# Second mixture of experts: early stacks, four shared batches first, rows added by index to four planes

**Profile.** One profiled execution on the slowest core, in us unless ns is written; L12 is line 12 of the kernel. 1 busy time (PEld: TensorE's weight loads), 2 busy tenths in 40 slices (PEclk: granted clock), 3 DMA queues, 4 the chain that ended last, 5 costly groups with the idle time before them and its releaser, 6 DMA issues. The chain is left out here.

```text
span 1234.9 us, 23558 instructions
## 1 busy us (share of the span) xinstructions
PE 952.0 (77%) x6065; PEld 753.7 (61%) x6066; DVE 741.6 (60%) x2320; ACT 498.8 (40%) x1040; POOL 440.3 (36%) x537
## 2 busy tenths in 40 slices
PE   2948899898528999984845997888507999999883
PEld 2836677676314666663734775666306888888783
DVE  3556467665526666656937676776625666666564
ACT  1412344445203444431521654455205666666530
POOL 1030013332412443342212114244443666666633
PEclk9967899999658999996985999999758999999997
DMA  5887877885722333316749766573127666666154
GB/s 196 297 206 173 180 167 192 189 208 204 267 78 94 105 120 121 122 64 200 270 149 167 158 125 162 117 182 118 44 86 213 206 202 211 204 198 197 54 190 157
DMA packets 128853, 203.49 MB, mean 165 GB/s; under 512 B 15436, under 2 KB 93976, under 8 KB 125456
## 3 DMA queue, kind: packets, MB, share of 16 engines
q1 hardware_dynamic: 116464, 172.54, 50.8%
q0 software_dynamic: 10624, 27.80, 6.5%
q10 hardware_dynamic: 1696, 2.36, 0.6%
HBM read 109.98 MB, written 93.72 MB: 165 GB/s over the span
## 5 line engine op out<-in xcount | busy, mean ns | idle before, releaser
L900 DVE TENSOR_REDUCE neg_max<-ps_s 128x2 f32<-128x512 f32 x256 | 171.5, 686 | 91.8 <-PE ps_s L736 81.0
L1048 ACT ACTIVATE probs<-ps_p 128x512 f32<-128x512 f32 x256 | 150.6, 598 | 182.7 <-PE ps_p L764 178.3
L736 PE MATMUL ps_s<-k_stack,q_stack 65*128 65x256 f32 (+1 forms) x512 | 136.8, 366 | 33.2 <-DMA q_stack<-qd 21.0
L764 PE MATMUL ps_p<-q_stack,k_stack 128*128 128x256 f32 x512 | 126.6, 332 | 0.0
L736 PEld LDWEIGHTS ps_s<-k_stack,q_stack 65*128 65x128 f32 (+1 forms) x512 | 98.5, 215 | 44.6 <-issue 21.0
L2205 POOL DMA_INDIRECT expert_parts<-ye,sum_row x96 | 105.3, 1097 | 25.1 <-issue 25.1
L1508 POOL DMA_INDIRECT slots_in<-m_xn,slot x96 | 94.9, 989 | 33.6 <-issue 33.6
L764 PEld LDWEIGHTS ps_p<-q_stack,k_stack 128*128 128x128 f32 x512 | 100.0, 195 | 10.9
L1736 ACT ACTIVATE ht<-ps_m0ht,m_ln 128x128 f32<-128x128 f32 x160 | 60.2, 457 | 91.4 <-PE ps_m0ht L1707 91.4
L1699 PE MATMUL ps_m0h<-m_w,xgt 128*128 x160 | 81.0, 630 | 10.8 <-ACT xgt L1729 9.5
L1269 POOL TENSOR_TENSOR m_rstd<-m_var,minus_half 128x2 f32<-128x2 f32 x16 | 11.6, 724 | 206.6 <-DVE m_var L1263 198.6
(11 more groups left out here) (279 smaller groups left out, 2465.9 us busy)
## 6 DMA issues: line engine op xcount, KB each, us to landing
m_w<-in_m_w SPq DMA_DIRECT2D x96, 256.0 KB, 3.5
slots_in<-zero_row SPq DMA_DIRECT2D x8, 2176.0 KB, 10.2
k_stack<-kd SPq DMA_DIRECT2D x96, 128.0 KB, 4.5
q_stack<-qd SPq DMA_DIRECT2D x96, 128.0 KB, 6.1
slots_in<-zero_row SPq DMA_DIRECT2D x40, 272.0 KB, 2.7
xe<-slots_in SPq DMA_DIRECT2D x32, 272.0 KB, 2.6
kd<-k_parts SPq DMA_DIRECT2D x32, 256.0 KB, 2.7
vd<-v_ones SPq DMA_DIRECT2D x16, 512.0 KB, 3.7
```

The costliest lines, as they stand in the source:

```text
L736: last = nc.tensor.matmul(bank[:, qt], QS[u][0:rows, n, qt * P:(qt + 1) * P], KS[u][0:rows, n], start=not masked, stop=not masked or qt == ...
L764: last = nc.tensor.matmul(bank[:, kt], KS[u][:, h, kt * P:(kt + 1) * P], QS[u][:, h], start=in_rows and not masked, stop=not masked and in ...
L900: nc.vector.tensor_reduce(NMAX[u][:, :, n], ps_s[n % 2][:], AX.X, ALU.max, negate=True).then_inc(reduced, 1)
L1048: nc.scalar.activation(PT[:, h % NP], ps_p[h % 2][:], ACT.Exp).then_inc(probs_done, 1)
```

**Timings so far.**

| what | value |
|---|---|
| time, median of 3 runs | 1234.58 us (1233.1 to 1238.26) |
| profiled execution, its own time | 1236.7 us |
| span of its profile | 1234.9 us |
| busy: TensorE, VectorE, ScalarE, GpSimd | 952.0, 741.6, 498.8, 440.3 us |
| TensorE busy from 657 to 900 us (second attention) | 194.4 of 243 us |
| TensorE busy from 900 to 928 us | 0 |
| TensorE busy from 943 to 1165 us (experts), granted clock | 211.7 of 222 us, 1.00 |
| TensorE busy from 1213 to 1235 us | 4.3 of 22 us |
| in the chain, first up products of two experts in a row | 1057.77 and 1064.92 us |
| in the chain, down products of two shared batches in a row | 1193.70 and 1199.38 us |

**Task.**

```python
x = x + L0_xattn(layernorm(x), ctx);  x = x + L0_ffn(layernorm(x))      # 8 experts, 2 per token
x = x + L1_xattn(layernorm(x), ctx);  x = x + L1_ffn(layernorm(x))
# L1_ffn: 32 experts, 4 per token, at most cap = 320 tokens per expert
buf_tok = full(E * cap + 1, N).at[dest].set(tok)[:-1]                    # slots; an empty slot has token N
xe  = xp[buf_tok].reshape(E, cap, 256)
h   = silu(xe @ w1) * (xe @ w3)
out = (h @ w2) * buf_w.reshape(E, cap, 1)
y   = zeros((N + 1, 256)).at[buf_tok].add(out)[:N]
z   = silu(xf @ sw1) * (xf @ sw3) @ sw2                                  # shared expert, every token
return y + z
```

**Patch.** The stacks of the second attention's first batch get memory of their own; GpSimd sets them during `combine_first`, and SyncE loads them there. The tables of the first experts are laid out so that `experts_first` keeps its buffers below them, and its row number is read ahead of the waits of the load. In `experts_second` four of the eight shared batches run first and four last; the first four experts' weights and rows are requested ahead of the loop, and rows without the lag of one; the split of w1 goes from GpSimd to VectorE; output rows are added by index (`compute_op=ALU.add`) to four planes of 2048 rows (plane by parity of the expert and by half of the experts); from the middle of the loop on, the first two planes are loaded and added to x tile by tile; the last two are loaded at the end, with six buffers for three.

```diff
@@ attention(..., early=None)
-            for heads in (slice(0, HH), slice(HH, H)):
+            for heads in (() if early else (slice(0, HH), slice(HH, H))):
                 nc.gpsimd.memset(QS[0][:, heads].bitcast(fp32), 0.0).then_inc(q_rows_set, 1)
...
-            for part in (0, 1):
+            for part in (() if early else (0, 1)):
                 sp.wait_ge(q_rows_set, part + 1)
                 sp.wait_ge(k_rows_set, part + 1)
                 load(0, 0, part)
...
-            for heads in (slice(0, HH), slice(HH, H)):
+            for heads in (() if early else (slice(0, HH), slice(HH, H))):
                 nc.vector.memset(KS[0][:, heads].bitcast(fp32), 1.0).then_inc(k_rows_set, 1)
             nc.vector.memset(KS[1][:].bitcast(fp32), 1.0).then_inc(k_rows_set, 1)
@@ experts_first
             def load(j, u):
+                row = sp.value_load(ROW[0:1, bass.ds(j, 1)], min_val=0, max_val=E0 * N - P)
                 sp.wait_ge(x_turned, j + 1)
                 sp.wait_ge(row_made, j * 2 + 2)
-                row = sp.value_load(ROW[0:1, bass.ds(j, 1)], min_val=0, max_val=E0 * N - P)
@@ combine_first(p, c, early)
+                if s == LOAD_STACKS:
+                    sp.wait_ge(q_rows_set, 2)
+                    sp.wait_ge(k_rows_set, 2)
+                    sp.wait_ge(kv.stored[0], 2 * kv.STORES)
+                    sp.wait_ge(q.stored[0], 2 * 32)
+                    for part in (0, 1):
+                        load_stacks(sp, c, 1, k_stack, q_stack, 0, part, stacks_loaded[part])
...
+                if s < H:
+                    rows = slice(s, s + 1)
...
+                    ins = nc.gpsimd.memset(q_stack[:, rows].bitcast(fp32), 0.0)
...
+                    ins = nc.gpsimd.memset(k_stack[:, rows].bitcast(fp32), 1.0)
@@ experts_second, SyncE
-            in_steps(sp, E1, [(1, load_rows), (0, load_weights)], NB)
+            for u in range(NB):
+                load_weights(u, u)
+            for u in range(NB):
+                load_rows(u, u)
+            def load_early(t, u):
+                for v in range(NB):
+                    sp.wait_ge(row_sent[v], HALF1 // NB * ADDS)
+                sp.wait_ge(early_added, t + 1)
+                sp.dma_start(early[u], c["parts"][0:2 * N].rearrange("(k t p) d -> t p k d", k=2, p=P)[bass.ds(t, 1)]
+                             .rearrange("o p k d -> (o p) k d")).then_inc(early_loaded[u], 16)
+            in_steps(sp, E1, [(0, behind_first(load_weights)), (0, behind_first(load_rows))], NB, late=[(LOAD_LAG, NT, load_early)], late_from=LATE)
...
-                for k in range(K1):
-                    at = 1 + k * N + b * S
+                for k in (0, 1):
+                    at = (2 + k) * N + b * S
@@ experts_second, GpSimd
-            def split(e, u):
-                pool.wait_ge(w_high, e * 2 + 1)
-                nc.gpsimd.tensor_tensor(upw[1][u % 2][:, 0], w[u][:, 0], upw[0][u % 2][:, 0].bitcast(fp32), ALU.subtract)\
-                    .then_inc(w1_low, 1)
...
                     nc.gpsimd.indirect_dma_start(c["parts"], bass.IndirectOffsetOnAxis(ap=row[u][0:n, s:s + 1], axis=0),
-                                                 ys[u][0:n, s], None, bounds_check=ROWS1 - 1, oob_is_err=False)\
+                                                 ys[u][0:n, s], None, bounds_check=PLANES * N - 1, oob_is_err=False,
+                                                     compute_op=ALU.add)\
                         .then_inc(row_sent[u], 16)
-            in_steps(pool, E1, [(0, split), (3, add_rows)], NB, first=2)
+            in_steps(pool, E1, [(3, add_rows)], NB, first=2)
             for b in range(B):
-                pool.wait_ge(z_loaded[b], 16 * K1)
+                pool.wait_ge(z_loaded[b], 32)
                 z = Z[b % NZ]
-                for k in (0, 2):
-                    nc.gpsimd.tensor_tensor(z[:, k], z[:, k], z[:, k + 1], ALU.add).then_inc(z_paired, 1)
+                nc.gpsimd.tensor_tensor(z[:, 0], z[:, 0], z[:, 1], ALU.add).then_inc(z_paired, 1)
@@ experts_second, TensorE (ScalarE and VectorE in the same order)
+            pe.wait_ge(F.shared_low, 1)
+            shared(0, FIRST)
             in_steps(pe, E1, [(0, turn), (1, up), (2, down)], NB)
-            pe.wait_ge(F.shared_low, 1)
-            in_steps(pe, B, [...])
+            shared(E1 + FIRST, B - FIRST)
@@ experts_second, VectorE
             def split(e, u):
                 dve.wait_ge(w_high, e * 2 + 1)
+                nc.vector.tensor_tensor(upw[1][u % 2][:, 0], w[u][:, 0], upw[0][u % 2][:, 0].bitcast(fp32), ALU.subtract)\
+                    .then_inc(w1_low, 1)
                 nc.vector.tensor_tensor(upw[1][u % 2][:, 1], w[u][:, 1], upw[0][u % 2][:, 1].bitcast(fp32), ALU.subtract)\
                     .then_inc(w23_low, 1)
...
+            def add_early(t, u):
+                dve.wait_ge(early_loaded[u], use_of(t, u, NB) * 16 + 16)
...
+                nc.vector.tensor_tensor(early[u][:, 0], early[u][:, 0], early[u][:, 1], ALU.add).then_inc(early_first, 1)
+                dve.wait_ge(early_first, t + 1)
+                nc.vector.tensor_tensor(at, at, early[u][:, 0], ALU.add).then_inc(early_added, 1)
...
+            in_steps(dve, E1, [(0, low_x), (1, gate), (1, low_gated), (0, split), (1, weigh)], NB,
+                     late=[(ADD_LAG, NT, add_early)], late_from=LATE)
+            shared(E1 + FIRST, range(FIRST, B), add_chosen)
```

More of the change, by code:

```diff
@@ L45 @@
 NS = len(SLOT_TILES)
-SPARES = 4
-ROWS1 = 1 + K1 * N + SPARES * CAP
+PLANES = 4
+HALF1 = E1 // 2
 class Program:
@@ L516, in first_projections, with load_stacks, attention @@
     kv.psum.close()
-def attention(p, c, l, R, fill, F=None):
+def load_stacks(sp, c, l, k_stack, q_stack, b, part, loaded):
+    heads = slice(part * HM, (part + 1) * HM)
+    for name, buf, parts in (("kd", k_stack, (0, 1, 0)), ("qd", q_stack, (0, 0, 1))):
+        for row, hl in enumerate(parts):
+            src = c[f"{name}{l}"][hl, bass.ds(b, 1), part].rearrange("o (e h) t -> (o e) (h t)", h=HM)
+            sp.dma_start(buf[row * DH:(row + 1) * DH, heads].rearrange("e h t -> e (h t)").bitcast(fp32), src).then_inc(loaded, 16)
+def attention(p, c, l, R, fill, F=None, early=None):
     nc = p.nc
@@ L550, in attention @@
     OT = p.sb(f"attn_t{l}", [P, KT, S], fp32)
+    below_stacks = p.top
+    KS, QS = [None, None], [None, None]
+    for u in (1, 0):
+        if u == 0 and early:
+            KS[0], QS[0] = early
+        else:
+            KS[u], QS[u] = (p.sb(f"{n}_stack{l}{u}", [P, H, S], fp32r) for n in "kq")
+    if fill:
+        p.top = below_stacks
+        tables_over_stacks(p, c)
     p.top = start
-    if fill:
-        tables_over_stacks(p, c)
-        p.top = start
     psum = ExitStack()
@@ L659, in load @@
                     sp.wait_ge(shifted, (b - 2) * H + (part + 1) * HH)
[L660 to L665, removed]
+                load_stacks(sp, c, l, KS[u], QS[u], b, part, loaded[u][part])
             def load_v(b, u):
@@ L1074, in attention, with in_steps @@
     psum.close()
-def in_steps(engine, n, stages, unroll=2, first=1):
+def in_steps(engine, n, stages, unroll=2, first=1, late=(), late_from=0):
     most = max(lag for lag, _ in stages)
@@ L1082, in in_steps @@
     last = n // unroll
+    late_end = max([lag + m for lag, m, _ in late], default=0)
     def step(s, place):
@@ L1087, in step, with steps @@
                 f(s - lag, (place - lag) % unroll)
[L1089 to L1095, removed]
+        if not isinstance(s, int) and place >= unroll or isinstance(s, int):
+            for lag, m, f in late:
+                if not isinstance(s, int) or 0 <= s - lag < m:
+                    f(s - lag, (place - lag) % unroll)
+    def steps(a, b):
+        for s in range(a, b):
+            step(s, s % unroll)
+    steps(0, unroll * first)
+    if late:
+        middle = min(lag for lag, _, _ in late) // unroll
+        with engine.Fori(0, middle - first) as i:
+            for place in range(unroll):
+                step(i * unroll + unroll * first + place, place)
+        steps(unroll * middle, unroll * late_from)
+        with engine.Fori(0, last - late_from) as i:
+            for place in range(unroll):
+                step(i * unroll + unroll * late_from + place, place + unroll)
+    else:
+        with engine.Fori(0, last - first) as i:
+            for place in range(unroll):
+                step(i * unroll + unroll * first + place, place)
+    steps(unroll * last, max(n + most, late_end))
 def routing_constants(p, c):
@@ L1130, in _ @@
             nc.vector.tensor_copy(c["token"][:], c["token_i"][:, 0:NT]).then_inc(made, 1)
-            nc.vector.tensor_copy(c["spare"][:].rearrange("p u s -> p (u s)"), c["token_i"][:, NT:]).then_inc(made, 1)
+            nc.vector.tensor_copy(c["plane_row"][:], c["token_i"][:, NT:]).then_inc(made, 1)
             dve.wait_ge(made, 8)
-            nc.vector.tensor_scalar(c["choice_row"][:], c["count"][:, 0:K1].unsqueeze(1).broadcast_to([P, NS, K1]), float(N), None,
```

(143 more changed lines are left out.)

29 lines of the change are left out of this document (13 added, 16 removed).

**Predicted.** The prediction took a ring through VectorE's gating and w3 split to bound the second experts' loop. Its terms, 19.5 + 4 - 22.8 - 7 + 2 - 6, summed to -10 us, or 1224 us, range 1206 to 1244.

**Effect.** Run time stayed within half a per cent, down by 0.44%.

| what | before | after |
|---|---|---|
| time, median of 20 runs | 1234.07 us (1230.09 to 1238.26) | 1229.47 us (1223.51 to 1234.05) |
| ratio of the times, 95% interval | | 0.9956 [0.9943, 0.9969] |
| profiled execution, its own time; span | 1236.7; 1234.9 us | 1225.5; 1223.7 us |
| busy: TensorE, VectorE, ScalarE, GpSimd | 952.0, 741.6, 498.8, 440.3 us | 954.1, 753.4, 500.2, 446.0 us |

The kernel is 4.6 us faster; 10 were forecast. The profiled executions lie 11.2 us apart: the one of after is 4 us under its median, the one of before 2.6 over.

A forecast was written before the change was run, and what follows sets the result against it.

The forecast's parts named there:

- The ring: Second experts' loop: w1 split in VectorE's order ahead of the w3 split makes each of 32 experts 0.61 us longer, +19.5 us.
- Four shared batches ahead of the loop: Ahead of the second experts' loop: four batches at 5.69 us fit into most of TensorE's 28.8 us wait, +4 us.
- Four shared batches fewer at the end: Behind the second experts' loop: four shared batches are gone from the end, -22.8 us.
- The end behind the last shared addition: Kernel's end: loads fit under the shared batches, about 3.5 us of additions stay of 10.6 us, -7 us.
- Early additions left over: After the second experts' loop: some early additions are left over and cost +2 us.
- Early stacks: Second attention: the first reduction, until now behind loads of the stacks, starts 6 us earlier, -6 us.
- The strongest way to the other side: Second experts' loop: adding sends pace it at 9 us an expert instead of 7.8, about 1262 us; chance of slower 0.18.

**Why the direction was right and the size was off.**

The kernel became 0.4% faster (4.6 us), where 10 us were forecast. A gain of over 0.5% had been given a chance of 0.64, a time within 0.5% one of 0.18; the second came. That the direction came out owes part of it to luck: a gain of 4.4 us that the forecast did not know made up for terms that were too good.

**The main cause of so small a gain.** The other parts of the change are worth about 25 us, and one part takes some 20 of them back: the split of w1, moved from GpSimd into VectorE's order ahead of the split of w3. Gating, its low half, the splits and the next expert's up product form a ring, a chain of waits that closes once per expert, and one more operation in it makes each of 32 experts 0.6 us longer (7.18 to 7.78 us). Three runs show it: the split moved ahead of the gating on the same engine gives a ratio of 0.979 to the kernel before; the split left on GpSimd 0.981; the split alone moved in the old kernel 1.015. The whole change gives 0.9956.

**The ring, forecast +19.5 us: right.** The runs put it at 18 to 20 us. What the forecast took from the trace was the distance of two neighbouring splits, 0.61 us, not their duration of 0.69. The Trainium skill, "VectorE: DVE Perf Modes", section "The TRN2 errata", states 691 ns for an fp32 add of two tensors at 512 elements; the trace agrees on the single operation (0.69 us), and shows that in a row of them 0.61 us is what the path pays.

**Four shared batches ahead of the loop, forecast +4 us: right.** The first up product came 29.2 us after its block's start, before 24.6: 4.6 us. Of the 28.8 us that TensorE waited there before, 19.1 lay inside the block (909.37 to 928.47); four batches of 5.7 us are 3.7 more than that. The old wait varies: in the old kernel with the split alone moved the first up product came after 22.1 us.

**Four shared batches fewer at the end, forecast -22.8: a little too small.** From the first shared product behind the loop to the last shared addition it took 49.4 us before and 25.1 after: -24.3.

**The end behind the last shared addition, forecast -7: this step failed.** The forecast took 10.6 us for it, from 1216.34 to the last chosen addition at 1226.95, and said that the loads would fit under the shared batches and that 3.5 us of additions would stay. But the row at 1216.34 is the seventh of eight shared additions; the eighth started at 1219.81, so only 7.1 us were there. And 5.9 stayed: the step gave -1.2 us, and with the stores behind it -3.3 (from the last shared addition to the end of the span 15.1 us before, 11.8 after). The loads of the first six batches did fit: GpSimd had paired them by 1207.7, and VectorE made its first chosen addition at 1208.82. Those of the last two batches waited for the first two stores (issued at 1209.96 and 1211.54), and the last pair was added only from 1216.35 on. With two more buffers, so that no load waits for a store, the ratio was 0.9932 against 0.9956, some 3 us less, though the intervals overlap. With all eight shared batches at the end the kernel took only 6 us more than the changed one, although in its trace the shared products behind the loop take 22.5 us longer and an expert's first up product comes only 5.1 us sooner: 4.5 us pass behind the last shared addition instead of 11.8.

**Early additions left over, forecast +2: too small.** It was 3.7 us: from the last expert's first product to the first shared one 12.2 us became 15.9. TensorE's wait ahead of that shared product grew from 2.6 to 4.8 us, and VectorE, which made early additions until 1186.2, ended it.

**Early stacks, forecast -6: right in the place, not in the net.** The first reduction of the second attention came 5.9 us earlier within its block. The clearing of semaphores moved ahead of `combine_first` costs 2.9 us there, and from the start of `combine_first` to that of the attention the pair of traces gives back only 1.6: 4.6 us in all. The forecast looked at the gain alone.

**Missed: the row number read early.** It was not in the sum. With the row number read behind the waits again, as before, the changed kernel takes 4.4 us more (ratio 0.9992 against 0.9956). So the measured 4.6 us hold a gain that the forecast did not know, and without it the kernel would have been 1 us faster, not 10. By the traces the terms for the shared batches at the end with what follows them (2.1 us), for the early additions (1.7) and for the stacks (1.4) were too good by about 5 us together.

**The strongest way to the other side** was that adding writes would pace the loop at 9 us. They did not: with the split out of the ring the period was 7.2 us with adding writes too, although an adding send landed later there (5.0 us at the median; a writing one 3.6 in the kernel before).

What stays open: the two profiled executions lie 11.2 us apart and the medians 4.6. Of the difference 3.5 us arose ahead of the placing, in work that is all but unchanged; in the eight kernels traced, old and new, that point lies anywhere from 347.2 to 354.6 us, so this is spread. The other 3 were not assigned.

**What to carry to other kernels.**

An operation moved to an engine with idle time cost 0.6 of its 0.69 us in every round here, because it landed between the two operations of a ring on that engine; the same operation a few places earlier in the same order was free, worth 20 of 1229 us. Look for the row that names what ended the bottleneck's wait, and keep everything else out of the order just ahead of that operation. When products at the end are taken away, ask which transfers they hid: here 7 us came back as loads and stores. And count the rows of a group before taking one as the last: here the seventh of eight stood for the eighth.

**What the runs showed of the hardware.**

A row send by index that adds to DRAM keeps GpSimd 1531 ns for up to 128 rows of 1 KB, one that writes 1097 ns. From issue to landing the median is 3.6 us for the writing sends of the kernel before, and 5.0 and 4.9 us for the adding ones of two kernels whose profile shows it (the split ahead of the gating; all shared batches last). GpSimd could be kept busy for some 181 of 200 us (sends at 1633 ns, the split at 1388 ns), waiting for another engine for 1.8 of them, and the loop kept its period of 7.2 us. The Trainium skill, "Perfetto Trace Analysis", section "Optimizing Scalar/DVE Operations", says that moving work between GpSimd and VectorE might not help, as the two share an SBUF read port. Here the move of one split back to GpSimd took 18 us off the changed kernel (ratio 0.9956 to 0.9807). No run separates what the port costs; whatever it is, the place in the order was worth more.
